# Attention's MLP: the rounded half of the gelu comes from a second ACT activation of the same PSUM bank, and DVE keeps only the subtraction

## The chip, the cores and the metric

One Trainium2 chip, one core of it. The number that counts is the device time of the kernel in microseconds, here as the median of several executions. The engines are TensorE (PE in the profile), VectorE (DVE), ScalarE (ACT), GpSimd (POOL) and SyncE (SP).

## The reference, cut to what matters

```python
x = L0_attn_x                                   # (4, 2048, 256), float32
xn = _layernorm(x)
s = _L0_attn_ref(xn, ...)                       # linear attention with a conv and an MLP
g = _silu(_L0_ffn_ref(xn, ...))                 # a second block: attention, router, 16 experts
return x + s * g

# in _L0_attn_ref, for each of the 4 x 2048 rows:
attn = layer_norm(attn + local, lna_g, lna_b)
h = gelu(attn @ W1 + b1, approximate=False) @ W2 + b2    # W1: 256 x 1024, W2: 1024 x 256
return attn + h + x
```

The change touches only what lies between the two matrix products of this MLP, the gelu of a 2048 x 1024 array for each of four batches.

## The kernel before, in words

Products in full float32 precision are made of three products of a faster type (float32r). Each operand is split into a high part, which is the value rounded to that type, and a low part, which is the value less the high part. `split_product` (lines 126 to 128) issues high x high, high x low and low x high. So every activation that feeds such a product must exist twice, here as `gel_s = (gel_hi, gel_lo)`, each 128 x 8 x 256.

The attention is computed by `attend`, called twice, each time for two batches in a loop: first with `scatters=True` (beside it, rows are scattered to the experts' buffers by POOL's indirect DMAs, `buf_d<-lt`), and after the experts' stage with `scatters=False` (beside it, the experts' rows are gathered, `job_picked<-h_d`, mixed by DVE and joined with attention's result). I call these the scatter batches and the gather batches. A batch has 16 tiles of 128 rows (`BT`). In its last loop, over `i in range(BT + 6)`, every engine works through the same software pipeline, each in its own order, and they meet only through semaphores:

- step i of PE: the numerator (line 1346) of tile i, the transpose (1358) of tile i-1, the conv (1367, 1370) of tile i-3, the transpose (1380) of tile i-4; then, at even i from 6 on, the MLP's first product for a pair of tiles (`PAIR = 2`), and at odd i from 7 on the second product for the same pair (1402 and `split_product`, twice 25 matmuls);
- the first product has 8 chunks f of 128 hidden columns (`F_CHUNKS`), 6 matmuls of 128x256 each. Chunks 0 and 1 go to PSUM bank 0, 2 and 3 to bank 1, 4 and 5 to bank 0 again, 6 and 7 to bank 1. Chunk 4 waits for the gelu of chunk 1, chunk 6 for that of chunk 3 (`gel_made`);
- step i of ACT: the normalisation (1211, `tk<-bank,cnorm`), the copies after the transposes (1226, 1234), and at even i the 8 gelus (1247). A gelu starts when both chunks of its bank are there. It writes `gel[:, f % 4]`, four slots of `tk`. Between chunks 3 and 4 ACT runs one normalisation (`norm_attention`), which waits for POOL's `cnorm` (lines 1060 to 1063);
- DVE, at even i: for each chunk a copy that rounds (1600, `gel_hi<-tk`) and a subtraction (1602, `gel_lo<-tk,gel_hi`); then, in the gather batches, the mixing of two jobs (1424 to 1428);
- the second product waits for all 8 splits of its pair (`gel_split`), before its first matmul, line 1402;
- POOL: four tiny operations for each normalisation (1060 to 1063), two indirect DMAs (1082 or 1085), two 128x256 operations on SBUF (1119, 1120).

There are 8 pairs to a batch and 32 in all.

Of the kernel before, what the change touches and what calls it, by code (L numbers as in the profile page):

```python
# [25 lines left out]
ACT = mybir.ActivationFunctionType  # L26
AX_X = mybir.AxisListType.X

P = 128
# [4 lines left out]
BT = NB // P  # L34
# [97 lines left out]
def build(nc, a, out):  # L132
    nc.disable_value_cache = True
    ctx = ExitStack()
    with ctx:
# [6 lines left out]
        bank = [ctx.enter_context(nc.psum_tensor(f"bank{i}", [P, 512], F32)) for i in range(8)]  # L142
# [717 lines left out]
        def attend(first, scatters):  # L860

            JOBS = SCATTERS if scatters else 2 * BT
            with ExitStack() as mem:
# [104 lines left out]
                with nc.Block() as block:  # L968
# [163 lines left out]
                    def _(act):  # L1132
                        with act.Fori(0, 2) as h:
# [84 lines left out]
                            for i in range(BT + 6):  # L1218
                                if 0 <= i - 4 < BT and not amid_hidden(i - 1):
                                    norm_attention(i - 4)  # L1220
                                k = i - 1
                                if 0 <= k < BT:
                                    act.wait_ge(attn_turned, b * BT + k + 1)
                                    if k == 0:
                                        act.wait_ge(score_done, b * 2 + 2)
                                    act.activation(attnt[:, :, 2 + k * P:2 + (k + 1) * P],
                                                   bank[4][:, 0:E].rearrange("p (j c) -> p j c", j=HALVES), ACT.Copy).then_inc(attnt_made, 1)
                                k = i - 4
                                if 0 <= k < BT:
                                    g, r = k // PAIR, k % PAIR  # L1230
                                    act.wait_ge(an_turned, b * BT + k + 1)
                                    if r == 0 and g >= 2:
                                        act.wait_ge(up_done, b * (PAIRS_A * F_CHUNKS) + (g - 1) * F_CHUNKS)
                                    act.activation(ant_s[g % 2][0][:, :, r * P:(r + 1) * P],
                                                   bank[4][:, 0:E].rearrange("p (j c) -> p j c", j=HALVES), ACT.Copy).then_inc(ant_high, 1)
                                k = i - 5
                                if 0 <= k < BT and k % PAIR == PAIR - 1:
                                    g = k // PAIR
                                    for f in range(F_CHUNKS):
                                        at = b * (PAIRS_A * F_CHUNKS) + g * F_CHUNKS + f  # L1240
                                        if f == F_CHUNKS // 2 and amid_hidden(i):
                                            norm_attention(i - 3)
                                        if f % 2 == 0:
                                            act.wait_ge(up_done, at + 2)
                                        if g * F_CHUNKS + f >= 4:
                                            act.wait_ge(gel_split, b * (2 * PAIRS_A * F_CHUNKS) + 2 * (g * F_CHUNKS + f - 3))
                                        act.activation(gel[:, f % 4], bank[f // 2 % 2][:, f % 2 * PAIR * P:(f % 2 + 1) * PAIR * P], ACT.Gelu, bias=b1c[:, f:f + 1]).then_inc(gel_made, 1)  # L1247
                                k = i - 6
                                if 0 <= k < BT and k % PAIR == PAIR - 1:
                                    silu([own(k - 1), own(k)])  # L1250
# [3 lines left out]
                    def _(pe):  # L1254
                        with pe.Fori(0, 2) as h:
# [81 lines left out]
                            for i in range(BT + 6):  # L1337
# [45 lines left out]
                                if 0 <= k < BT and k % PAIR == PAIR - 1:  # L1383
                                    g = k // PAIR
                                    pe.wait_ge(ant_made, b * BT + k + 1)
                                    for f in range(F_CHUNKS):
                                        if f % 2 == 0 and g * F_CHUNKS + f >= 4:
                                            pe.wait_ge(gel_made, b * (PAIRS_A * F_CHUNKS) + g * F_CHUNKS + f - 2)
                                        mm = split_product(pe, bank[f // 2 % 2][:, f % 2 * PAIR * P:(f % 2 + 1) * PAIR * P],
                                                           [[w[:, j, f * P:(f + 1) * P] for w in w1_s] for j in range(HALVES)],  # L1390
                                                           [[w[:, j] for w in ant_s[g % 2]] for j in range(HALVES)])
                                        mm.then_inc(up_done, 1)
                                k = i - 6
                                if 0 <= k < BT and k % PAIR == PAIR - 1:
                                    g = k // PAIR
                                    pe.wait_ge(gel_split, b * (2 * PAIRS_A * F_CHUNKS) + 2 * (g + 1) * F_CHUNKS)
                                    for r in range(PAIR):
                                        n = g * PAIR + r
                                        if n >= 2:
                                            pe.wait_ge(s_made, b * BT + n - 1)  # L1400
                                        dst = bank[7 if n % 2 == 0 else 3][:, 0:E]
                                        pe.matmul(dst, one_rows[:], brow2[:, ROW_OUT:ROW_OUT + E], start=True, stop=False)
                                        mm = split_product(pe, dst, [[w[:, f, r * P:(r + 1) * P] for w in gel_s] for f in range(F_CHUNKS)],
                                                           [[w[:, f] for w in w2_s] for f in range(F_CHUNKS)], start=False)
                                        mm.then_inc(down_done, 1)
# [3 lines left out]
                    def _(dve):  # L1409
# [5 lines left out]
                        with dve.Fori(0, 2) as h:  # L1415
# [146 lines left out]
                            for i in range(BT + 6):  # L1562
# [29 lines left out]
                                if 0 <= k < BT and k % PAIR == PAIR - 1:  # L1592
                                    g = k // PAIR
                                    if g >= 1:
                                        dve.wait_ge(down_done, b * BT + g * PAIR)
                                    for f in range(F_CHUNKS):
                                        at = b * (2 * PAIRS_A * F_CHUNKS) + 2 * (g * F_CHUNKS + f)
                                        hi, lo = gel_s
                                        dve.wait_ge(gel_made, b * (PAIRS_A * F_CHUNKS) + g * F_CHUNKS + f + 1)
                                        dve.tensor_copy(hi[:, f], gel[:, f % 4]).then_inc(gel_split, 1)  # L1600
                                        dve.wait_ge(gel_split, at + 1)
                                        dve.tensor_tensor(lo[:, f], gel[:, f % 4], hi[:, f], ALU.subtract).then_inc(gel_split, 1)  # L1602
                                    jobs((), [own(k - 1), own(k)])
                                k = i - 6
# [201 lines left out]
```

## Time and profile before

| what | value |
|---|---|
| median of 3 executions | 2302.94 us (2302.5 to 2305.48) |
| the profiled execution's own time | 2310.01 us |
| its span, first to last instruction | 2308.2 us |
| mean granted TensorE clock over the span | 0.912 |
| busy: PE, DVE, ACT, POOL | 1897.7, 1493.7, 829.9, 930.1 us |
| L1247, the gelus | 256 times, 472 ns, 106.1 us |
| L1600, the rounding copies | 256 times, 381 ns, 97.5 us |
| L1602, the subtractions | 256 times, 518 ns, 132.5 us |

The profile is of one execution; an instruction's duration includes its latency, so that instructions that follow each other on one engine overlap, and the distance of their starts is what one costs. An idle time in brackets is that of the engine just before the instruction, with what ended it.

### The profile page before, as it was taken

What the parts mean: (1) busy time and instruction counts of PE and PEld (TensorE: products, weight loads), DVE (VectorE), ACT (ScalarE), POOL (GpSimd) and SP (SyncE); (2) the same over time, 40 slices, a digit from 0 to 9 for tenths busy, and PEclk for the clock granted to TensorE, in tenths of its full rate; (3) what the DMA queues carried; (4) which work ended last, traced back from release to release, by engine and by line L of the source; (5) the groups of instructions that cost most, each with busy time, mean ns of one, the idle gap of its engine ahead of it and who ended that gap; (6) DMA issues with size and microseconds to landing.
All of it is one profiled execution on the core that took longest, in us unless ns stands there. A gap on an engine that the chain in (4) does not pass through costs nothing. (4 is left out here: it accounts for less than half of the span.)

```text
span 2308.2 us, 43949 instructions
## 1 busy us (share of the span) xinstructions
PE 1897.7 (82%) x12647; PEld 1664.1 (72%) x12648; DVE 1493.7 (65%) x3800; ACT 829.9 (36%) x1976; POOL 930.1 (40%) x1404
## 2 busy tenths in 40 slices
PE   1777777638899878998799999999678897578888
PEld 1455555426689865898799999999455887465887
DVE  3688787744455443565588787776574677564677
ACT  2455444415433244232233333333352332352322
POOL 4344344305545355453323333220560554560553
PEclk7788888869999989999899999999788999798999
DMA  4323322111211112111344443342441122341112
GB/s 146 114 101 125 126 100 100 49 47 53 81 59 58 40 55 74 62 51 40 119 124 124 120 122 109 118 122 73 127 122 44 40 63 70 112 119 42 46 57 70
DMA packets 154822, 197.44 MB, mean 86 GB/s; under 512 B 19913, under 2 KB 140047, under 8 KB 152542
## 3 DMA queue, kind: packets, MB, share of 16 engines
q1 hardware_dynamic: 111598, 124.26, 17.6%
q0 software_dynamic: 16928, 49.43, 7.0%
q10 hardware_dynamic: 26064, 20.99, 2.7%
q8 instruction: 105, 1.72, 0.3%
q14 instruction: 127, 1.04, 0.2%
HBM read 107.34 MB, written 88.21 MB: 85 GB/s over the span
## 5 line engine op out<-in xcount | busy, mean ns | idle before, releaser
L1667 ACT ACTIVATE hid<-bank 128x512 f32<-128x512 f32 x160 | 95.8, 598 | 331.1 <-PE bank L128 326.7
L126 PE MATMUL bank<-rows_hi,up_hi 128*128 128x256 f32 x640 | 188.4, 294 | 6.1 <-POOL up_lo L1733 6.1
L128 PE MATMUL bank<-rows_hi,up_lo 128*128 128x256 f32 x640 | 181.8, 284 | 0.0
L127 PE MATMUL bank<-rows_lo,up_hi 128*128 128x256 f32 x640 | 181.7, 284 | 0.0
L128 PE MATMUL bank<-down_hi,hid_lo 128*128 128x256 f32 x640 | 181.2, 283 | 0.0
L126 PE MATMUL bank<-down_hi,hid_hi 128*128 128x256 f32 x640 | 181.1, 283 | 0.0
L127 PE MATMUL bank<-down_lo,hid_hi 128*128 128x256 f32 x640 | 181.1, 283 | 0.0
L1770 DVE TENSOR_TENSOR hid_lo<-hid,hid_hi 128x512 fp32r<-128x512 f32 x160 | 140.8, 895 | 55.1 <-ACT hid_hi L1667 53.9
L1085 POOL DMA_INDIRECT job_picked<-h_d,where x128 | 134.6, 1051 | 92.2 <-issue 24.4
L1082 POOL DMA_INDIRECT buf_d<-lt,where x128 | 131.8, 1030 | 93.1 <-issue 70.7
L1370 PE MATMUL bank<-wconv,knt 128*128 128x128 f32 x1280 | 156.3, 278 | 0.0
L1370 PEld LDWEIGHTS bank<-wconv,knt 128*128 128x128 f32 x1280 | 151.7, 195 | 0.0
L127 PE MATMUL bank<-w_lo,gel_hi 128*128 128x256 f32 x512 | 149.6, 292 | 0.0
L126 PE MATMUL bank<-w_hi,gel_hi 128*128 128x256 f32 x512 | 149.5, 292 | 0.0
L128 PE MATMUL bank<-w_hi,gel_lo 128*128 128x256 f32 x512 | 149.4, 292 | 0.0
L126 PE MATMUL bank<-ant_hi,w_hi 128*128 128x256 f32 x512 | 145.7, 285 | 0.1
L127 PE MATMUL bank<-ant_lo,w_hi 128*128 128x256 f32 x512 | 143.1, 279 | 0.0
L128 PE MATMUL bank<-ant_hi,w_lo 128*128 128x256 f32 x512 | 143.0, 279 | 0.0
L1247 ACT ACTIVATE tk<-bank,b1c 128x256 f32<-128x256 f32 x256 | 106.1, 472 | 99.8 <-PE bank L128 90.9
L1732 POOL CAST up_hi<-up_w 128x1024 fp32r<-128x1024 f32 x16 | 16.6, 1039 | 310.1 <-PE bank L128 298.1
L1602 DVE TENSOR_TENSOR gel_lo<-tk,gel_hi 128x256 fp32r<-128x256 f32 x256 | 132.5, 518 | 9.4 <-DVE gel_hi L1600 0.7
L126 PEld LDWEIGHTS bank<-rows_hi,up_hi 128*128 128x128 f32 x640 | 123.4, 193 | 6.5 <-POOL up_lo L1733 6.5
(301 smaller groups left out, 5819.6 us busy)
## 6 DMA issues: line engine op xcount, KB each, us to landing
buf_d<-zeros SPq DMA_DIRECT2D x16, 1280.0 KB, 7.7
rows_in<-buf_d SPq DMA_DIRECT2D x80, 256.0 KB, 3.1
h_d<-h ACTq DMA_DIRECT2D x80, 256.0 KB, 3.5
xa<-in_x SPq DMA_DIRECT2D x20, 512.0 KB, 5.1
x<-in_x SPq DMA_DIRECT2D x16, 512.0 KB, 5.1
after_d<-after SPq DMA_DIRECT2D x16, 512.0 KB, 3.0
ln_d<-ln SPq DMA_DIRECT2D x16, 512.0 KB, 3.3
lt<-ln_d SPq DMA_DIRECT2D x64, 128.0 KB
```

Source lines behind the costliest of these rows:

```text
L126: pe.matmul(dst, hi, mhi, start=start and i == 0, stop=False)
L127: pe.matmul(dst, hi, mlo, start=False, stop=False)
L128: mm = pe.matmul(dst, lo, mhi, start=False, stop=end)
L1082: pool.indirect_dma_start(buf_d, rows, lt[p][:], None, bounds_check=SLOTS - 1, oob_is_err=False).then_inc(scattered[p], 16)
L1085: pool.indirect_dma_start(picked[p][:, k], None, h2_d, rows).then_inc(picked_in[p], 16)
L1247: act.activation(gel[:, f % 4], bank[f // 2 % 2][:, f % 2 * PAIR * P:(f % 2 + 1) * PAIR * P], ACT.Gelu, bias=b1c[:, f:f + 1]).then_inc(gel ...
L1370: mm = pe.matmul(conv[:, j * P:(j + 1) * P], attnt[:, j, k * P + tap:k * P + tap + P], wconv[:, j, tap], start=False, stop=j == 1 and tap ...
L1602: dve.tensor_tensor(lo[:, f], gel[:, f % 4], hi[:, f], ALU.subtract).then_inc(gel_split, 1)
L1667: act.activation(dst[:, 2 * half:2 * half + 2].rearrange("p f c -> p (f c)"), bank[half][:], ACT.Gelu_apprx_tanh).then_inc(e_hid, 1)
L1732: step(pool.tensor_copy(hi[:], w[:]))
L1770: dve.tensor_tensor(lo[:, part], hid[p][:, part], hi[:, part], ALU.subtract).then_inc(hid_split, 1)
```

## The change

ACT writes the high part itself: after the gelu that goes to `gel` it runs the same gelu of the same bank again, with the float32r tile `gel_hi` as its output. DVE no longer copies and only subtracts. The counts of both semaphores are adapted, and ACT waits for the second product of the pair before (`down_done`) ahead of its first gelu, since it now overwrites `gel_hi`.

```diff
@@ ACT @@
                 if g * F_CHUNKS + f >= 4:
-                    act.wait_ge(gel_split, b * (2 * PAIRS_A * F_CHUNKS) + 2 * (g * F_CHUNKS + f - 3))
-                act.activation(gel[:, f % 4], bank[...][...], ACT.Gelu, bias=b1c[:, f:f + 1]).then_inc(gel_made, 1)
+                    act.wait_ge(gel_split, at - 3)
+                if f == 0 and g >= 1:
+                    act.wait_ge(down_done, b * BT + g * PAIR)
+                for dst in (gel[:, f % 4], gel_s[0][:, f]):
+                    act.activation(dst, bank[...][...], ACT.Gelu, bias=b1c[:, f:f + 1]).then_inc(gel_made, 1)
@@ PE, first product @@
-                    pe.wait_ge(gel_made, b * (PAIRS_A * F_CHUNKS) + g * F_CHUNKS + f - 2)
+                    pe.wait_ge(gel_made, 2 * (b * (PAIRS_A * F_CHUNKS) + g * F_CHUNKS + f - 2))
@@ PE, second product @@
-            pe.wait_ge(gel_split, b * (2 * PAIRS_A * F_CHUNKS) + 2 * (g + 1) * F_CHUNKS)
+            pe.wait_ge(gel_split, b * (PAIRS_A * F_CHUNKS) + (g + 1) * F_CHUNKS)
@@ DVE @@
-                at = b * (2 * PAIRS_A * F_CHUNKS) + 2 * (g * F_CHUNKS + f)
                 hi, lo = gel_s
-                dve.wait_ge(gel_made, b * (PAIRS_A * F_CHUNKS) + g * F_CHUNKS + f + 1)
-                dve.tensor_copy(hi[:, f], gel[:, f % 4]).then_inc(gel_split, 1)
-                dve.wait_ge(gel_split, at + 1)
+                dve.wait_ge(gel_made, 2 * (b * (PAIRS_A * F_CHUNKS) + g * F_CHUNKS + f + 1))
                 dve.tensor_tensor(lo[:, f], gel[:, f % 4], hi[:, f], ALU.subtract).then_inc(gel_split, 1)
```

## Rows read from the trace of the kernel before

**Rows 1.** PE's waits, longest first: us, times, longest; 640 to 1105 us, then 1800 to 2308

```profile
PE bank L1402 <- DVE gel_lo L1602: 17.2, 14, 3.7
...
PE bank L1402 <- DVE gel_lo L1602: 35.9, 16, 3.5
```

**Rows 2.** Groups of ACT and DVE: busy us, mean ns, idle before them

```profile
L1247 ACT ACTIVATE tk<-bank,b1c 128x256 f32<-128x256 f32 x256 | 106.1, 472 | 99.8 <-PE bank L128 90.9 <-DVE gel_lo L1602 6.6 <-issue 0.6
...
L1600 DVE CAST gel_hi<-tk 128x256 fp32r<-128x256 f32 x256 | 97.5, 381 | 44.2 <-ACT tk L1247 43.2 <-issue 0.8
```

**Rows 3.** Timeline of a scatter pair: start us, length us, engine, line, operation

```profile
701.24 0.23 POOL L1060 TENSOR_SCALAR cnorm<-cmv 128x1 f32<-128x1 f32 x1 [1.76 <-DVE cmv L1583]
...
701.90 0.84 ACT L1247 ACTIVATE tk<-bank,b1c 128x256 f32<-128x256 f32 x2 [1.03 <-PE bank L128]
...
702.69 0.19 POOL L1063 TENSOR_TENSOR cnorm<-cnorm 128x1 f32<-128x1 f32 x1 [0.18 <-POOL cnorm L1062]
...
703.32 0.84 ACT L1247 ACTIVATE tk<-bank,b1c 128x256 f32<-128x256 f32 x2 [0.57 <-PE bank L128]
...
706.86 0.84 ACT L1247 ACTIVATE tk<-bank,b1c 128x256 f32<-128x256 f32 x2 [1.29 <-PE bank L128]
...
708.89 0.38 PE L1380 MATMUL bank<-ident,tk 128*128 128x128 f32 x2
...
709.68 0.38 PE L1402 MATMUL bank<-brow,one_rows 128*128 128x256 f32 x1 [0.40 <-DVE gel_lo L1602]
```

**Rows 4.** Timeline of a gather pair, ACT, DVE, POOL and PE

```profile
1846.82 0.84 ACT L1247 ACTIVATE tk<-bank,b1c 128x256 f32<-128x256 f32 x2 [0.70 <-PE bank L128]
...
1847.86 0.57 POOL L1060 TENSOR_SCALAR cnorm<-cmv 128x1 f32<-128x1 f32 x1 [0.29 <-POOL xnb L1120]
...
1850.53 0.56 ACT L1211 ACTIVATE tk<-bank,cnorm 128x256 f32<-128x256 f32 x1 [1.46 <-POOL cnorm L1063]
1851.00 1.56 ACT L1247 ACTIVATE tk<-bank,b1c 128x256 f32<-128x256 f32 x4
...
1853.80 0.38 PE L1380 MATMUL bank<-ident,tk 128*128 128x128 f32 x2
...
1854.81 0.72 POOL L1120 TENSOR_TENSOR xnb<-xnb,tk 128x256 f32<-128x256 f32 x1
...
1854.91 0.90 DVE L1602 TENSOR_TENSOR gel_lo<-tk,gel_hi 128x256 fp32r<-128x256 f32 x1
...
1855.95 0.38 PE L1402 MATMUL bank<-brow,one_rows 128*128 128x256 f32 x1 [1.77 <-DVE gel_lo L1602]
```

**Rows 5.** Timeline of PE: a batch's first, sixth, seventh and eighth pair

```profile
672.05 0.38 PE L1380 MATMUL bank<-ident,tk 128*128 128x128 f32 x2
672.19 0.37 PE L1402 MATMUL bank<-brow,one_rows 128*128 128x256 f32 x1
...
765.66 0.38 PE L1402 MATMUL bank<-brow,one_rows 128*128 128x256 f32 x1 [1.10 <-DVE gel_lo L1602]
...
784.07 0.57 PE L1402 MATMUL bank<-brow,one_rows 128*128 128x256 f32 x1 [3.73 <-DVE gel_lo L1602]
...
799.52 0.38 PE L1402 MATMUL bank<-brow,one_rows 128*128 128x256 f32 x1 [2.17 <-DVE gel_lo L1602]
```

**Rows 6.** PE in stretches of second products: busy (instructions), granted clock, DMA

```profile
784.10:788.50 4.40, 4.40 (x25) 0.65 0.00 0
799.60:804.00 4.40, 4.40 (x26) 0.64 0.00 0
...
1094.90:1098.00 3.10, 3.10 (x26) 1.00 0.00 0
...
2243.20:2248.40 5.20, 5.20 (x25) 0.53 0.02 5
```

**Rows 7.** Timeline of ACT in the experts' stage, where both halves are activations

```profile
1204.66 0.60 ACT L1667 ACTIVATE hid<-bank 128x512 f32<-128x512 f32 x1 [3.67 <-PE bank L128]
1205.15 0.59 ACT L1667 ACTIVATE hid_hi<-bank 128x512 fp32r<-128x512 f32 x1
```

More of the change, by code:

```diff
@@ L1245, in _ @@
                                         if g * F_CHUNKS + f >= 4:
-                                            act.wait_ge(gel_split, b * (2 * PAIRS_A * F_CHUNKS) + 2 * (g * F_CHUNKS + f - 3))
-                                        act.activation(gel[:, f % 4], bank[f // 2 % 2][:, f % 2 * PAIR * P:(f % 2 + 1) * PAIR * P], ACT.Gelu, bias=b1c[:, f:f + 1]).then_inc(gel_made, 1)
+                                            act.wait_ge(gel_split, at - 3)
+                                        if f == 0 and g >= 1:
+                                            act.wait_ge(down_done, b * BT + g * PAIR)
+                                        for dst in (gel[:, f % 4], gel_s[0][:, f]):
+                                            act.activation(dst, bank[f // 2 % 2][:, f % 2 * PAIR * P:(f % 2 + 1) * PAIR * P], ACT.Gelu,
+                                                           bias=b1c[:, f:f + 1]).then_inc(gel_made, 1)
                                 k = i - 6
```

## The prediction

> **What bounds the kernel now.** I read PE's list of waits first, for the two stretches in which this MLP runs, because PE is the busiest engine (1897.7 of 2308.2 us). There its first wait is the one the change aims at: the second product (line 1402) waits for DVE's last subtraction, 17.2 us in the scatter batches and 35.9 us in the gather batches, 53.1 us over 30 of 32 pairs [rows 1]. Next the groups of the two engines [rows 2]: the copies that go are 97.5 us of DVE, the gelus 106.1 us of ACT, which waits for PE most of its idle time. Then the timelines of single pairs, since a sum of waits does not say what stands just behind them.
>
> The scatter pair [rows 3]: the banks of the first product become ready every 1.41 us (701.90, 703.32). Two gelus last 0.84 us and one 0.47, so one costs 0.37. DVE needs about 0.66 us for a chunk against PE's 0.71, just in time, until POOL's operations hold it up. PE has other work between the products and is held for only 0.40 us. The gather pair [rows 4]: ACT's normalisation starts 3.71 us after the first gelu, because POOL's four small operations end late, and chunks 4 to 7 come at once. DVE then needs 0.66 us for each, and its last subtraction takes 0.90 beside POOL's L1120. PE, whose transpose (1380) was at 1853.80, starts the second product at 1855.95. A batch's seventh and eighth pair [rows 5] have little or nothing between the products: 3.73 and 2.17 us of idle.
>
> **The change, part by part.** Times are counted from the first gelu of a pair.
>
> *ACT, 256 gelus more.* Four in a row take 1.56 us [rows 4], so one costs 0.37 and a bank 1.49, against 1.41 of PE. That a second activation of the same bank into a float32r tile costs what the first does, the experts' stage shows: 0.60 and 0.59 us, 0.49 apart [rows 7]. The last of a bank's four gelus ends at 1.59 and 3.08. The 95 us of additional ACT time are not the cost; the cost is what PE waits for.
>
> The Trainium skill ("ScalarE: Activation LUTs", What ACT_TABLE_LOAD costs) gives 280 ns + 0.833 ns an element for an activation with a pointer bias, and 93 ns of overlap back to back. It would make the length 0.49 and the distance 0.40 where the rows have 0.47 and 0.37; by it a pair would lose 0.2 to 0.4 us more than below, and the sum would be some 7 us smaller.
>
> *PE, first product.* Chunk 4 may start when the gelus of chunks 0 and 1, now two each, are written: 1.59 + 0.09 = 1.68 instead of 1.04 (banks ready at 0 and 1.41, less the 0.37 from a bank's last matmul to the gelu). Chunk 6: 3.08 + 0.09 = 3.17 instead of 2.45. The first product ends 0.72 us later in every pair. The 0.09 is my choice for gelu to matmul; it moves the sum by as much per pair.
>
> *ACT, last banks.* The normalisation comes after chunk 3, at 2.98 if POOL is ready; third bank at max(2.98 + 0.47, 1.68 + 1.41 + 0.37) = 3.46; fourth at 4.95, last gelu ends at 4.95 + 1.59 = 6.54. DVE's subtraction (0.43) ends at 7.0, the second product can start at 7.1. In scatter pairs the last bank sometimes comes 0.7 us late even now (706.86 for 706.14 expected, [rows 3]); then 7.85.
>
> *DVE* loses the copy and one wait on itself per chunk, 0.23 to 0.29 us beyond the subtraction's 0.43; it has time to spare (0.43 in 0.74) and adds only the last subtraction and a stop beside POOL, up to 0.5 us (0.90 less 0.43, [rows 4]).
>
> *POOL.* L1060 takes 0.57 beside the copies [rows 4] and 0.23 alone, the chain to L1063's end 1.64 us [rows 3]. From 1847.86 this would end at 2.7 instead of 3.5, in time for 2.98. If subtractions alone hold POOL as long, it stays at 3.7 and the last gelu at 7.3.
>
 The 0.90 us beside L1120 agree; so this hold-up stays after the change, and the sentence speaks against counting the copies' whole time as won.
>
> *The additional wait* of ACT for `down_done` costs nothing: PE issues the first product of a pair after the second product of the one before, and ACT waits for the first product anyway. The ring of four slots needs the subtraction of four chunks earlier, 3 us back. Behind both waits on ACT stand the normalisation and the copies; line 1226 moves to about 6.8 (7.6 if POOL is late), PE's 1380 needs it at 7.7.
>
> Now by kind of pair. From transpose to second product without a wait there are 0.14 us [rows 5].
> - Scatter, first pair, 2 of them: no wait to give back (672.05 to 672.19), +0.75 each: +1.5.
> - Scatter, second to fifth, 8: 1380 at 6.99 moves to 7.71, the product to 7.85; now it is 7.78 [rows 3]. +0.07 each: +0.6.
> - Sixth pair of three batches (1.10 us idle, product at 7.78 [rows 5]): limited by the last subtraction, 7.1 to 7.85, I take 7.5: -0.9.
> - Gather, 11 pairs: idle 35.9 - 2x3.5 (seventh) - 2x2.2 (eighth) - 1.1 (a sixth) = 23.4, 2.1 each, and 0.25 more from start to start. 2.4 less 0.72 would be 1.65 each; 1380 then allows 7.85, the subtraction beside POOL 7.9 to 8.3. The pair of [rows 4] goes from 9.13 to about 8.1. I take -1.15 each: -12.6. Bounds: -0.4 (POOL's chain and stops unchanged) to -1.65.
> - Seventh pair, 4: at 8.07 now (the gather ones 7.87), afterwards 7.1 to 7.85. -0.45 each: -1.8.
> - Eighth pair, 4: nothing hides ACT; product at 6.30 now, then 7.1: +0.83 each: +3.3, and the next batch or the end waits for it.
>
> The sum is -9.9 us.
>
> *The clock.* After the longer waits TensorE runs at 1.2 instead of 2.4 GHz for a time: the 25 matmuls take 4.4 us at a granted 0.65 and 3.1 at 1.00 [rows 6]. There are seven such stretches in the 32 pairs, 1.3 to 2.1 us dearer each, 10.5 in all: the four seventh pairs (3.5 to 3.7 us idle), two gather pairs, and one of four eighth pairs (2.17 idle; 0.64 at 799.6, but 1.00 at 1094.9). Afterwards the two gather pairs wait under 1.2 us and should stay fast (-3.6); the seventh pairs wait about 2.4, between the eighth pairs' 2.17, of which one in four is slow, and 3.5, all slow: a gain of 0 to -5.6, I take little, -0.6. Together -4.
>
> **The sum and the time.** -9.9 - 4 = -14 us. The profiled execution would go from 2310.0 to 2296; it is 7 us above the median of the runs, so the median from 2302.9 to 2289. About 0.2%, 4.6 us, is what a measurement can tell from no change.
>
> **Rivals.**
> 1. *The clock gives nothing back.* Other waits fall into bad moments, as the eighth pair's now do. Then -9.9: 2293.
> 2. *POOL stays DVE's limit in the gather batches.* For it: 0.90 us of a subtraction beside L1120; against: one subtraction per 0.74 us leaves it room. 11 x -0.4 instead of -12.6, clock -2: -3.7, 2299, inside what can't be told.
> 3. *Slower: the pauses in the first product lower the clock.* Each pair now gets a pause of 0.64 us before chunk 4. For it: a clock that fell after 2.17 us of idle in one pair of four. Against: 0.4 to 1.1 us of idle beside a full clock in the scatter batches. At 1.4 us a time ten of 32 pairs use up the 14 us, from fourteen on it is slower by over 0.2%. All 32: 45 us dearer, 2334; half of them, 2297 + 14 = about 2311.
> 4. *ACT as the bound, slower too.* A bank's four gelus take 1.49 us against PE's 1.41, so every hundredth on a gelu counts. If two gelus with different outputs did not overlap at all (0.47 each, the upper bound from [rows 2]), the banks would come free at 1.97 and 3.85 and the second product at 8.65: +0.9 in eleven scatter and sixth pairs, +1.6 in two, +0.6 in four, +2.3 in four, only -0.5 in eleven; +19 instead of -9.9, some 2.9 us for each 0.01, 2318 in all. It decides from 0.42 on (no gain), and from 0.44 on it is slower by over 0.2%. Against it: 0.49 between the two of 0.60 us in [rows 7]. A little of it, 0.40, gives 2298.
> 5. *The change does nothing*, because PE is bound elsewhere in the gather batches. Against it: there the wait at 1402 is the only one on DVE's splits, and 1380 stood 2 us before it.
>
> **How the numbers follow.** Forecast 0.52, rival 1 0.24, rivals 2 and 5 together 0.12, rival 3 0.06, rival 4 0.06. Faster by over 0.2% are the first two, half of rivals 2 and 3 (where they hold in part): 0.84; slower is a third of rivals 3 and 4: 0.04; within, the rest: 0.12. The range goes from the gather pairs' full 1.65 with all of the clock's gain in seventh pairs (-9.9 - 5.5 - 3.6 - 5.6 = -24.6; less than one in ten below 2281, -22) to rival 2: 2299.
>
> **What would show it.** L1600 is gone and the second gelu is 256 more at 472 ns. Four gelus of a bank take 1.56 us. PE waits for ACT (`gel_hi`) before chunk 4, some 0.5 us in every pair, a wait not seen before. The wait at 1402 falls from 53 to under 25 us, what is left lies in seventh and eighth pairs. L1060 in gather pairs goes from 0.57 towards 0.24. Gather pairs' period falls from 20.3 to 19.2 us; scatter pairs' stays at 18.8. Wrong would be: a normalisation in gather pairs still 3.7 us after the first gelu; subtractions of 0.9 just ahead of 1402; or more than seven stretches at the lower clock.

## The result, and the profile after

The changed kernel takes 2297.7 us in the median of 20 executions, the kernel before, beside it on the same chips, 2305.7 us, also of 20. The ratio is 0.9966 (95% interval 0.9953 to 0.9979), so the change is worth 8 us, between 5 and 11. Single executions of one kernel differ by more than that (2289 to 2307 after), which is why the sizes below come from the lengths of stretches and not from the two spans. The profiled execution after took 2295.32 us with a span of 2293.6.

The page after, its engines first. An activation's duration includes its latency, so ACT's busy time counts overlaps.

```profile
PE 1898.3 (83%) x12647; PEld 1660.9 (72%) x12648; DVE 1414.8 (62%) x3544; ACT 916.1 (40%) x2232; POOL 930.8 (41%) x1404
```

Groups of instructions (mean ns of one, then the idle time before), and PE's list of waits over the whole run and then for 640 to 1105 us, the scatter batches:

```profile
L1250 ACT ACTIVATE gel_hi<-bank,b1c 128x256 fp32r<-128x256 f32 x256 | 125.0, 488 | 0.0
L1250 ACT ACTIVATE tk<-bank,b1c 128x256 f32<-128x256 f32 x256 | 124.0, 484 | 58.4 <-PE bank L128 58.3
...
L1603 DVE TENSOR_TENSOR gel_lo<-tk,gel_hi 128x256 fp32r<-128x256 f32 x256 | 133.4, 529 | 120.3 <-ACT gel_hi L1250 116.2 <-ACT tk L1250 3.3
```

```profile
PE bank L1406 <- DVE gel_lo L1603: 24.1, 20, 2.8
...
PE bank L126 <- ACT gel_hi L1250: 14.3, 32, 0.7
...
PE bank L1406 <- DVE gel_lo L1603: 8.8, 4, 2.3
...
PE bank L126 <- ACT gel_hi L1250: 7.3, 16, 0.7
```

PE's wait for the subtractions, 53.1 us before [rows 1], is 24.1 now. 14.3 us of new wait stand in each pair's first product, ahead of chunk 4, 32 times. These two rows alone would give 15 us, and the kernel gained 8: a wait that shrinks where the next one stands close behind it is not time won. In the scatter batches the first fell from 17.2 to 8.8, the second took 7.3, and the distance from one batch's first gelu to the next one's did not change (295.12 us before, 295.33 after).

The same gather pair as in [rows 4], now from timelines of DVE, POOL, ACT and PE (start, length in us). It begins with the last subtraction of the pair before it, because this turned out to be the place to start from:

```profile
1832.93 0.94 DVE L1603 TENSOR_TENSOR gel_lo<-tk,gel_hi 128x256 fp32r<-128x256 f32 x1
1833.80 0.82 DVE L1428 TENSOR_SCALAR job_picked<-job_picked,gate 128x256 f32<-128x256 f32 x1
...
1838.96 0.18 DVE L1587 BATCH_NORM_AGGREGATE cmv<-cstats 128x2 f32<-128x6 f32 x1
...
1851.37 1.80 DVE L1603 TENSOR_TENSOR gel_lo<-tk,gel_hi 128x256 fp32r<-128x256 f32 x2 [0.30 <-ACT gel_hi L1250]
```

```profile
1839.33 0.24 POOL L1060 TENSOR_SCALAR cnorm<-cmv 128x1 f32<-128x1 f32 x1 [4.87 <-DVE cmv L1587]
...
1842.23 1.19 POOL L1085 DMA_INDIRECT job_picked<-h_d,where  x1 [0.97 <-POOL cnorm L1063]
1843.72 0.96 POOL L1085 DMA_INDIRECT job_picked<-h_d,where  x1 [0.30 <-issue]
1844.71 0.75 POOL L1119 TENSOR_TENSOR tk<-tk,ga_row 128x256 f32<-128x256 f32 x1
1845.54 0.74 POOL L1120 TENSOR_TENSOR xnb<-xnb,tk 128x256 f32<-128x256 f32 x1
1846.57 0.24 POOL L1060 TENSOR_SCALAR cnorm<-cmv 128x1 f32<-128x1 f32 x1 [0.29 <-POOL xnb L1120]
...
1848.18 0.19 POOL L1063 TENSOR_TENSOR cnorm<-cnorm 128x1 f32<-128x1 f32 x1 [0.18 <-POOL cnorm L1062]
...
1851.92 0.96 POOL L1119 TENSOR_TENSOR tk<-tk,ga_row 128x256 f32<-128x256 f32 x1
```

```profile
1845.15 0.47 ACT L1250 ACTIVATE tk<-bank,b1c 128x256 f32<-128x256 f32 x1 [1.12 <-PE bank L128]
...
1847.65 0.52 ACT L1250 ACTIVATE gel_hi<-bank,b1c 128x256 fp32r<-128x256 f32 x1
1848.58 0.57 ACT L1211 ACTIVATE tk<-bank,cnorm 128x256 f32<-128x256 f32 x1 [0.41 <-POOL cnorm L1063]
...
1851.54 0.52 ACT L1250 ACTIVATE gel_hi<-bank,b1c 128x256 fp32r<-128x256 f32 x1
```

```profile
1846.77 0.39 PE L126 MATMUL bank<-ant_hi,w_hi 128*128 128x256 f32 x1 [0.42 <-ACT gel_hi L1250]
...
1852.73 0.38 PE L1384 MATMUL bank<-ident,tk 128*128 128x128 f32 x2
1853.31 0.38 PE L1406 MATMUL bank<-brow,one_rows 128*128 128x256 f32 x1 [0.20 <-DVE gel_lo L1603]
```

The second product starts 8.16 us after the pair's first gelu (1853.31 less 1845.15), 9.13 before. ACT's last gelu ends at 6.91. The subtractions that follow it end at 8.02, 1.11 later, since the last two take 1.80 us together beside POOL's L1119 at 1851.92; where POOL is quiet, in the scatter batches, the last one ends 0.46 after the last gelu.

**A loop without PE.** From here on I use four distances, read from such timelines in every gather pair: (a) from the end of the last subtraction of a pair to POOL's first small operation (L1060) of the next one; DVE's mixing of two jobs and the first statistics lie in it; (b) from that L1060 to the L1060 of the pair's second step, in which POOL works without a pause; (c) from there to ACT's normalisation; (d) from there to the end of the pair's last subtraction, with which it begins anew. Neither of PE's two products is in it, and yet the four add up to the period of the pair:

| kernel, the same pair (microseconds) | a | b | c | d | period |
|---|---|---|---|---|---|
| before | 4.98 | 7.24 | 2.67 | 5.28 | 20.16 |
| after | 5.46 | 7.23 | 2.01 | 4.59 | 19.29 |

The rows of before in which its pair's a begins and ends, with DVE's next operation between them:

```profile
1834.75 0.90 DVE L1602 TENSOR_TENSOR gel_lo<-tk,gel_hi 128x256 fp32r<-128x256 f32 x1
1835.57 0.34 DVE L1424 TENSOR_SCALAR job_picked<-job_picked,gate 128x256 f32<-128x256 f32 x1
...
1840.63 0.24 POOL L1060 TENSOR_SCALAR cnorm<-cmv 128x1 f32<-128x1 f32 x1 [5.26 <-DVE cmv L1583]
```

So 0.66 us went from c and 0.69 from d, and 0.48 came back in a: the last subtraction now lies on POOL's two large operations in such a way that DVE's next operation, L1428, falls on them as well and takes 0.82 us. Its like in the same pair of before, L1424, took 0.34. In the fourth pair of each gather batch a is 5.81, and the gain is 0.55 instead of 0.87. That c became shorter because DVE's copies are gone is not shown: with the additional gelus and all the copies (an experiment below) it is 2.06 in the same pair.

**The clock.** PE's second products after some waits (busy, granted clock):

```profile
785.30:789.90 4.60, 4.54 (x26) 0.65 0.00 0
1080.60:1083.80 3.20, 3.11 (x26) 1.00 0.00 0
1930.00:1934.70 4.70, 4.61 (x26) 0.64 0.15 43
1946.40:1951.20 4.80, 4.67 (x26) 0.64 0.02 5
2226.90:2231.70 4.80, 4.70 (x26) 0.64 0.02 5
```

Six of the 32 pairs still have a stretch in which TensorE ran at 1.2 instead of 2.4 GHz, worth 8.7 us by the length of their first 25 matmuls; before there were seven, worth 10.5.

**The added wait.** The last matmul of a pair's second chunk and its first gelu, before and then after:

```profile
701.51 0.28 PE L128 MATMUL bank<-ant_hi,w_lo 128*128 128x256 f32 x1
701.90 0.48 ACT L1247 ACTIVATE tk<-bank,b1c 128x256 f32<-128x256 f32 x1 [1.03 <-PE bank L128]
```

```profile
704.03 0.28 PE L128 MATMUL bank<-ant_hi,w_lo 128*128 128x256 f32 x1
704.51 0.48 ACT L1250 ACTIVATE tk<-bank,b1c 128x256 f32<-128x256 f32 x1 [1.11 <-PE bank L128]
```

The distance of the two starts is 0.39 us before and 0.48 after (in gather pairs 0.41 and 0.49). It is 0.48 to 0.50 in every experiment below too, with copies or without (except a scatter batch's fifth pair with two gelus for each chunk, 0.75), and all of them keep ACT's wait for `down_done`; a batch's first pair has no such wait in the code, and there it is 0.59 to 0.60 before and after. No run takes out this wait alone, but every pair that has it shows the longer distance, and what it waits for has ended some 5 us before. So I put it at 0.08 us in each of 28 pairs, 2.3 in all, which no wait in PE's list shows.

The four batches, each from its first gelu to its last second product, took 138.8, 137.6, 149.6 and 150.2 us before and 138.0, 136.5, 145.9 and 148.4 after: 7.4 us, which agrees with the measured 8. Another 6.3 us by which the two profiled executions differ lie between the last pair of the third batch and the first of the fourth (204.4 us before, 198.1 after from first gelu to first gelu), where no instruction was changed; the medians of 20 executions, 8 us apart, do not show them, and in the profiles of the experiments this stretch takes 195.4 to 204.2 us.

### The profile page after: what moved, and what is told of

The parts are those of the page before. It is cut to its first block and busy times, and to the rows that moved or that the text cites. A ratio compares the mean times of both kernels' runs of the same rounds, so it can differ in the third digit from the quotient of the medians.

```text
span 2293.6 us, 43721 instructions
## 1 busy us (share of the span) xinstructions
PE 1898.3 (83%) x12647; PEld 1660.9 (72%) x12648; DVE 1414.8 (62%) x3544; ACT 916.1 (40%) x2232; POOL 930.8 (41%) x1404
## 5 line engine op out<-in xcount | busy, mean ns | idle before, releaser
L126 PE MATMUL bank<-ant_hi,w_hi 128*128 128x256 f32 x512 | 150.6, 294 | 14.3 <-ACT gel_hi L1250 14.3
L1250 ACT ACTIVATE tk<-bank,b1c 128x256 f32<-128x256 f32 x256 | 124.0, 484 | 58.4 <-PE bank L128 58.3
L1733 POOL CAST up_hi<-up_w 128x1024 fp32r<-128x1024 f32 x16 | 17.2, 1075 | 308.7 <-PE bank L128 298.3
```

The source lines that it names most:

```text
L126: pe.matmul(dst, hi, mhi, start=start and i == 0, stop=False)
L1250: act.activation(dst, bank[f // 2 % 2][:, f % 2 * PAIR * P:(f % 2 + 1) * PAIR * P], ACT.Gelu, bias=b1c[:, f:f + 1]).then_inc(gel_made, 1)
```

## The experiments

All kernels were timed beside the kernel before. Ratios are to it. They were made from the changed kernel, so those called "before" and the one with the additional gelus have ACT's added wait too, and by it some 2.3 us that the kernel before does not have.

| run | time, us | ratio (95%) | batches, us |
|---|---|---|---|
| the change | 2297.7 | 0.9966 (0.9953 to 0.9979) | 138.0, 136.5, 145.9, 148.4 |
| scatter batches alone | 2302.8 | 0.9991 (0.9973 to 1.0008) | |
| gather batches alone | 2295.2 | 0.9966 (0.9949 to 0.9983) | |
| every second chunk by ACT | 2289.0 | 0.994 (0.9916 to 0.9963) | 135.5, 135.4, 142.1, 145.1 |
| the additional gelus without the relief | 2314.0 | 1.0039 (1.0022 to 1.0057) | 143.2, 142.3, 150.8, 152.2 |
| the change, POOL lighter (gain left out) | 2279.3 | 0.9913 (0.9882 to 0.9944) | 136.5, 138.0, 136.5, 138.8 |
| before, POOL lighter (gain left out) | 2271.0 | 0.9857 (0.9826 to 0.9889) | 132.9, 132.9, 138.6, 140.2 |
| the change, residual later on POOL | 2299.4 | 0.9971 (0.9951 to 0.9991) | |
| every second chunk, residual later | 2299.7 | 0.998 (0.9965 to 0.9996) | |
| before, gain moved to DVE | 2290.7 | 0.9932 (0.991 to 0.9955) | 133.7, 134.8, 140.4, 142.6 |
| the change, gain moved to DVE | 2294.1 | 0.996 (0.9937 to 0.9982) | 138.2, 137.9, 139.1, 140.5 |
| every second chunk, gain moved to DVE | 2273.1 | 0.9871 (0.9844 to 0.9897) | 132.3, 133.8, 136.9, 138.6 |

**Where the gain is: one of the two kinds of batch alone.** A set `BY_ACT` says for which chunks ACT writes the high part; for the others DVE copies, as before. The counts on both semaphores follow from it.

```diff
+BY_ACT = (0, 1, 2, 3, 4, 5, 6, 7) if scatters else ()      # scatter batches alone
+BY_ACT = () if scatters else (0, 1, 2, 3, 4, 5, 6, 7)      # gather batches alone
-for dst in (gel[:, f % 4], gel_s[0][:, f]):
+for dst in (gel[:, f % 4], gel_s[0][:, f])[:2 if f in BY_ACT else 1]:
...
+if f not in BY_ACT:
+    dve.tensor_copy(hi[:, f], gel[:, f % 4]).then_inc(gel_split, 1)
...
```

> The change in the two scatter batches alone, the old split in the gather batches. If the terms of the sum for first to eighth pairs hold as the changed kernel's trace shows them (+0.75 in 2, 0 to +0.04 in 8, -0.7 in 2, -1.0 in 2, +0.75 in 2), the scatter batches gain 0 to 2 us besides the clock: ratio 0.999 to 1.000. If the change's gain were spread over all batches alike: 0.998.

> The change in the two gather batches alone. The gather pairs gained 0.5 to 1.0 us each in the changed kernel's trace, 8 us together, the eighth pairs lost 0.75 each: 5 to 8 us in all, ratio 0.9965 to 0.998, about the whole of what the change gave. If the gain were spread over all batches alike: 0.998, and as much in e2.

The gather batches alone give the whole ratio of the change, the scatter batches alone nothing that can be told (2302.8 against 2304.0). In the scatter batches two things cancel, as the sum had it: product at 7.77 us where 7.68 to 7.90 was, first and eighth pair 0.75 later, sixth and seventh earlier.

**How much of it ACT should do: every second chunk.**

```diff
+BY_ACT = (1, 3, 5, 7)
```

> ACT writes the high part by a second gelu for the odd chunks only, DVE copies it for the even ones. Theory A (what ACT's second gelus cost is the pause of the first product before chunk 4 and the later last bank): a bank then needs three gelus, 1.12 us, less than PE's 1.41, so the pause goes; the second product of the second to fifth scatter pair starts 7.1 us after the first gelu instead of 7.77, of the first pair at 7.0, of the eighth at about 6.1 instead of 7.05. In all 10 to 17 us under the changed kernel, ratio to the kernel before 0.989 to 0.993. Theory B (DVE's load is the point, ACT's is free): half of DVE's relief is given up, so it lies between the kernel before and the changed one, ratio about 0.998.

2289.0, better than the full change. Each bank then has three gelus instead of four, so PE's pause before chunk 4 is gone and the scatter pairs' period is 18.44 us (18.85 in the change, 18.8 before); the eighth pair's product starts at 6.26 instead of 7.05. In the gather batches c is longer than in the change (2.34), but d is shorter, 4.23. The batches are 10.7 us shorter together than the change's. By the ratios it is 6 us, with intervals that overlap, and a little less than I had expected: the second to fifth scatter pair's product starts at 7.36 and not at 7.1.

**What the additional gelus cost by themselves.** The kernel before, with its copies, its subtractions and a second gelu of the same bank into a spare slot of `tk` that nobody reads.

```diff
-for dst in (gel[:, f % 4], gel_s[0][:, f]):
+for dst in (gel[:, f % 4], tk[:, 9 + f % 4]):
```

> The kernel before (DVE copies and subtracts) with ACT's second gelu of every chunk added, written to a slot of tk that nobody reads; PE waits for both, DVE for the first. It is the change's cost without its relief. If the up stage's pause is the cost as I had it: PE idles about 0.45 us before chunk 4 in all 32 pairs, the first pair of a scatter batch loses 0.75, the second to fifth about 0.1 to 0.5, the gather pairs up to 0.5, the eighth little, because DVE is late there anyway: 4 to 14 us slower than before, ratio 1.002 to 1.006. If ACT's work lay wholly beside other work: 1.000.

7 us slower than before by the medians, 9 by the ratio. PE's list of waits, whole run:

```profile
PE bank L1424 <- DVE gel_lo L1624: 38.3, 28, 3.4
...
PE bank L126 <- ACT tk L1268: 14.1, 32, 0.7
```

The pause before chunk 4 is there with the same 14 us as in the change. So this wait is the gelus' and not something of the split, and it is paid in every pair. Most of the loss lies in the scatter batches, 9.1 of the 12.3 us by which the four batches are longer. The gather batches show something else. POOL's first small operation, its last one and ACT's normalisation in the pair of the table above, here with all of DVE's copies:

```profile
1856.48 0.42 POOL L1078 TENSOR_SCALAR cnorm<-cmv 128x1 f32<-128x1 f32 x1 [0.29 <-POOL xnb L1138]
...
1858.13 0.19 POOL L1081 TENSOR_TENSOR cnorm<-cnorm 128x1 f32<-128x1 f32 x1 [0.18 <-POOL cnorm L1080]
```

```profile
1858.54 0.56 ACT L1229 ACTIVATE tk<-bank,cnorm 128x256 f32<-128x256 f32 x1
```

c is 2.06 instead of 2.67, and the period 19.63 instead of 20.16, though DVE copies as much as before. Over the eleven gather pairs the second product starts 2.4 us earlier than in the kernel before, of the 8.2 us that the change gives there. So c depends on how POOL's operations fall on DVE's, and not only on how many of them there are; why they fall better here was not tested.

**What holds the gather pairs: less work for POOL.** In both kernels the multiplication by the gain (L1119) is done on one column alone, and the gain is left out of the residual. b should lose what L1119 loses.

```diff
-step(pool.tensor_tensor(gained, an[i % 2], ga_row[:], ALU.mult))
-step(pool.tensor_tensor(xnb[:, i], xnb[:, i], gained, ALU.add))
+step(pool.tensor_tensor(gained[:, 0:1], an[i % 2][:, 0:1], ga_row[:, 0:1], ALU.mult))
+step(pool.tensor_tensor(xnb[:, i], xnb[:, i], an[i % 2], ALU.add))
```

> The changed kernel, but POOL's multiplication by the gain (L1119, 0.8 us a step) works on one column instead of 256, and the addition takes the ungained values: the gain is left out of the residual. Theory 1 (in the gather batches a pair is bound by a loop over POOL: normalisation's small operations, two gathers, two residual operations, then ACT's normalisation, gelus 4 to 7, DVE): the small operations (L1060) start right after DVE's statistics instead of 0.3 us behind L1120, gather pairs fall from 19.3 to 20.0 us to PE's 18.8 or 18.9, the waits of the second product in gather pairs one to five go to about zero; 5 to 8 us under the changed kernel. Theory 2 (only the stop of the last subtraction beside L1120 counts): it still stops, at most 0.3 us a gather pair less, 0 to 3 us in all.

> The kernel before, POOL's multiplication on one column (the gain left out of the residual). Theory 1 (POOL's operations of a step, one after the other, are the loop that binds the gather pairs, before the change too): L1060 starts at the statistics, the normalisation 2.1 instead of 3.7 us after the first gelu, gather pairs fall from 20.3 to about 19 us; 12 to 20 us faster than before although DVE keeps its copies, ratio 0.991 to 0.995. Theory 2 (DVE's copies are what binds them): 0 to 5 us.

POOL in the changed kernel with less work, both L1078 (the L1060 of the other kernels) of one pair:

```profile
1835.88 0.24 POOL L1078 TENSOR_SCALAR cnorm<-cmv 128x1 f32<-128x1 f32 x1 [5.27 <-DVE cmv L1605]
...
1841.36 0.20 POOL L1137 TENSOR_TENSOR tk<-tk,ga_row 128x1 f32<-128x1 f32 x1
1841.64 0.73 POOL L1138 TENSOR_TENSOR xnb<-xnb,tk 128x256 f32<-128x256 f32 x1
1842.66 0.24 POOL L1078 TENSOR_SCALAR cnorm<-cmv 128x1 f32<-128x1 f32 x1 [0.29 <-POOL xnb L1138]
```

And in the kernel before with less work, the second of a pair's two:

```profile
1832.38 0.63 POOL L1078 TENSOR_SCALAR cnorm<-cmv 128x1 f32<-128x1 f32 x1 [0.29 <-POOL xnb L1138]
```

b falls to 6.78 in the change (1835.88 to 1842.66) and to 6.68 in before. In the change the loop is then as fast as PE's own period in the scatter batches (18.56 to 19.16 against 18.85), the gather pairs' product starts at 7.7 to 7.9, and another 18 us are gone, where I had expected 5 to 8. In before it is worth 33 us by the ratio, where I had expected 12 to 20: in the period of the gather pair 0.56 by b, 1.50 by d (3.78 instead of 5.28, as the last subtractions no longer fall on L1119), less 0.48 by a. c, which I had expected to fall, is as long as ever (2.76), with 0.63 us for an operation of 128x1 beside the copies. Less work on POOL is worth four times what the change gave, a third of it in the scatter batches (132.9 twice, from 138.8 and 137.6), where the second product then starts at 7.05 instead of 7.78. With less work on POOL the change looks like a loss, 2279 with it and 2271 without it, though these are four executions each and the two intervals touch. The batches say where: with it the scatter batches are 8.7 us longer (the pause before chunk 4), the gather batches 3.5 shorter.

**Only the order of POOL's work.** If it were the collision with the last subtractions alone, it would be enough to run the residual (L1119, L1120) a step later, behind the next small operations.

```diff
+if not scatters and i >= 1:
+    residual(i - 1)          # behind the small operations, ahead of the indirect DMAs
...
-step(pool.tensor_tensor(gained, an[i % 2], ga_row[:], ALU.mult))
-step(pool.tensor_tensor(xnb[:, i], xnb[:, i], gained, ALU.add))
```

> The changed kernel, in the gather batches POOL runs the two residual operations of step i after the small operations of step i+1, ahead of the gathers, with all its work kept. Theory 1: no stop of DVE's last subtraction (the residual falls beside the first chunks), L1060 starts up to 1 us earlier; gather pairs 18.8 to 19.2 us, 4 to 10 us under the changed kernel, ratio to before 0.992 to 0.995. Theory 2': POOL's sum of work in a step is the bound whatever its order; only the local stop goes, 0 to 3 us.

> Odd chunks' high parts by ACT, and the residual deferred as in e7. If the two gains add: scatter pairs 18.4 us as in e1, gather pairs 18.5 to 18.9; ratio to before 0.987 to 0.991. If POOL's sum of work bounds the gather pairs: as e1, 0.993 to 0.995.

The collision went away (d 3.94 instead of 4.59), and nothing was won: 2299.4, and 2299.7 with every second chunk, which is 10 us more than without the new order and missed both of my expectations. The timelines of POOL and DVE of the first show what took its place:

```profile
1841.01 0.24 POOL L1078 TENSOR_SCALAR cnorm<-cmv 128x1 f32<-128x1 f32 x1 [5.86 <-DVE cmv L1613]
...
1845.90 1.08 POOL L1103 DMA_INDIRECT job_picked<-h_d,where  x1 [0.89 <-DVE job_x L1474]
1847.28 0.96 POOL L1103 DMA_INDIRECT job_picked<-h_d,where  x1 [0.30 <-DVE cmv L1613]
1848.31 0.24 POOL L1078 TENSOR_SCALAR cnorm<-cmv 128x1 f32<-128x1 f32 x1
```

```profile
1857.64 0.35 DVE L1454 TENSOR_SCALAR job_picked<-job_picked,gate 128x256 f32<-128x256 f32 x1 [1.88 <-DMA job_picked<-h_d,where]
```

b is 7.30 (one residual is still in it, only the other one), and the indirect DMAs go out later, so that DVE waits 1.88 us for their rows and a grows to 6.6 to 7.0. So this run shows that the new order is no gain, but not what the collision alone is worth: it brought a wait of its own.

**The gain on DVE, with everything computed.** DVE has time right after `ant_lo`; it takes the multiplication, with two buffers.

```diff
+dve.tensor_tensor(gained[k % 2], an[k % 2], ga_row[:], ALU.mult).then_inc(gain_made, 1)
...
-step(pool.tensor_tensor(gained, an[i % 2], ga_row[:], ALU.mult))
-step(pool.tensor_tensor(xnb[:, i], xnb[:, i], gained, ALU.add))
+pool.wait_ge(gain_made, b * BT + i + 1)
+pool.tensor_tensor(xnb[:, i], xnb[:, i], gained[i % 2], ALU.add).then_inc(res_step, 1)
...
```

> The kernel before with its own split (DVE copies and subtracts), but the multiplication by the gain moves from POOL to DVE, behind the subtraction of ant_lo, into one of two buffers; POOL only adds. All of the reference is computed. Theory 1 (POOL's chain binds the gather pairs): POOL's step gets 0.8 us shorter, DVE's 0.4 us longer; 8 to 20 us faster than before, ratio 0.991 to 0.996, without any second gelu. Rival (DVE's load binds): no gain or a loss, 1.000 to 1.003.

> Second gelu for the odd chunks, DVE's copy for the even ones, and the gain on DVE. If the relief of POOL and that of DVE add: gather pairs 18.5 to 19 us, ratio 0.984 to 0.989, the fastest so far that computes everything. If POOL's relief makes DVE's unnecessary: as e9.

> The changed kernel (second gelu for all chunks) and the gain on DVE. The gather pairs should reach PE's 18.85 as in e4, the pause before chunk 4 stays: ratio 0.990 to 0.993, slower than e10 and no faster than e9.

| kernel (microseconds) | a | b | c | d | period |
|---|---|---|---|---|---|
| before, gain on DVE | 6.93 | 6.49 | 2.34 | 3.77 | 19.52 |
| every second chunk, gain on DVE | 7.08 | 6.49 | 2.15 | 3.21 | 18.94 |

Both b and d fall, and a grows, here for another reason than in the run before. POOL in the kernel before with the gain on DVE:

```profile
1841.78 0.72 POOL L1136 TENSOR_TENSOR xnb<-xnb,tk 128x256 f32<-128x256 f32 x1 [6.68 <-DVE tk L1613]
1842.59 0.28 POOL L1078 TENSOR_SCALAR cnorm<-cmv 128x1 f32<-128x1 f32 x1
```

POOL's addition waits for DVE's multiplication (L1613), and L1078, which stands behind it in POOL's order, starts 1.6 us after DVE's statistics are there (1840.99) and not at once. DVE does not wait for a DMA in this pair; with every second chunk by ACT it does, for 0.57 us. On the kernel before that alone gives 13 us by the medians, more than the change. With every second chunk by ACT it is 2273.1, 31 us under the kernel before and 22 (by the ratios) to 25 (by the medians) under the changed one, with all of the reference computed: the best version found. The two reliefs add: 0.7% from the gain, 0.6% from every second chunk, 1.3% together. Part of that lies in the scatter batches, which this edit also changes (132.3 and 133.8, from 138.8 and 137.6). PE's waits in its whole run and from 1795 to 1960 us, the first gather batch:

```profile
PE bank L1422 <- DVE gel_lo L1625: 15.1, 8, 2.0
...
PE bank L1422 <- DVE gel_lo L1625: 4.0, 2, 2.0
```

What is left is eight waits in the seventh and eighth pairs. With all chunks by ACT it is 2294.1, worse than my 0.990 to 0.993: its gather batches are 2 us longer each than with every second chunk, its scatter batches 4 to 6.

## Why the prediction was right or wrong

The direction was right and the time lies in the range; the size was too large, 14 us forecast and 8 measured.

**The step that failed: POOL, and with it the gather pairs' term, -12.6 us.** The step said: from 1847.86 POOL's chain "would end at 2.7 instead of 3.5, in time for 2.98". The small operations did become shorter in this pair (L1060 from 0.57 to 0.24, the four with their gaps from 2.67 to 2.01 us with ACT's start), though in others L1060 takes 0.42 to 0.47 beside the subtractions alone, and the additional gelus gave nearly the same 2.06 with the copies in place. But I left their start where it was relative to the first gelu. In the changed pair L1060 starts 1.42 us after the first gelu, 1.04 before, and the normalisation at 3.43 (1848.58 less 1845.15) instead of 2.98. In other pairs it starts at 3.4 to 4.2, and at 5.7 in the fifth pair of the last batch, which was late before as well (5.84). POOL's start hangs on the loop a, b, c, d and not on PE's first product; as PE's part became earlier, POOL's seemed later. The second product came 0.53 to 0.99 us earlier in a pair, 0.75 in the mean, 8.2 us over eleven pairs instead of 12.6: 4.4 are missing, the largest part of the missing 6. That POOL is what holds them is shown by the lighter POOL (pairs at 7.7 to 7.9 at once). How much of POOL's part is the length of its chain, and how much the collision with the last subtractions, stays open.

The stop beside POOL was in the forecast with "up to 0.5". It is 0.65 (1.11 after the last gelu where 0.46 is undisturbed), since it hits two subtractions, and then L1428, which I had not counted. The Trainium skill ("SBUF — State Buffer", Who interferes with whom) says that a DVE operation with two SBUF inputs contends with POOL operations that read SBUF; the trace agrees for the subtraction. L1428, with one input of that size, took 0.82 instead of 0.34 us there.

**A second step that failed: the added wait, put at nothing.** The text said that ACT's wait for `down_done` "costs nothing", because ACT waits for the first product anyway. What it waits for is long done, and still the first gelu starts 0.08 us later behind PE in 28 pairs: 2.3 us that no term had.

**Rival 2** (POOL stays DVE's limit in the gather batches) was thus half right: in its mechanism more than the forecast, in its size (-0.4 a pair, 2299) less. I had argued against it with DVE's room between two subtractions, which did not matter here: it is the last subtraction that the product waits for.

**ACT's cost was right.** The last gelu of a pair ends at 6.45 us in the scatter batches (forecast 6.54), PE stands before chunk 4 in each of the 32 pairs (14.3 us, 0.45 each; "some 0.5"). The distance of two gelus is 0.36 (1845.15 to 1847.65 for seven), which was 0.37 in the forecast. The Trainium skill ("ScalarE: Activation LUTs", What ACT_TABLE_LOAD costs) has figures from which I estimated 0.40, by which the sum would have been 7 us smaller; the trace does not agree with it, and that this sum would have been near the result is an accident. Rival 4 fell with it, and rival 3 too: after these pauses the first product keeps its pace, and the last gelu ends at 6.45 in nearly all scatter pairs.

**The other terms.** First pairs +1.5 forecast and +1.5 measured (product at 7.77, from 7.00). Scatter pairs +0.6 and about 0. Sixth pairs -0.9 and -1.4 (7.09 in two of them, 7.80 in the third). Seventh pairs -1.8 and -2.2. Eighth pairs +3.3 and +3.0 (7.05, from 6.30). With the gather pairs' -8.2 the sum of the measured terms is -7.3, where -9.9 was forecast. The added wait takes 2.3 of it back, the clock gives some 2 more, and that makes the 7.4 us by which the four batches became shorter.

**The clock, -4 us, stays open.** In the two profiles it gave -1.8 by these stretches and -2.4 by the length of all second products. Of the two gather pairs that were to become fast one did; the other is slow as before though PE now waits only 0.4 us just ahead of it (2226.9, clock 0.64; 1.8 us more just before that, ahead of line 1384). One of the two scatter batches' seventh pairs became fast and the other not, after the same wait of 2.06 us. And two of four eighth pairs have such a stretch, which were one of four. Over the profiles of these kernels the time lost in such stretches went from 3.0 us (the change with POOL lighter) to 11.2 (the additional gelus). So a part of a few microseconds can't be told from one execution of each, and rival 1 (the clock gives nothing, 2293) can't be told from the forecast in this either.

**Of the things to look for**: L1600 gone, 256 gelus more, the new wait, 24.1 for "under 25", 0.24 for L1060 in this pair, and scatter pairs at 18.8 were as forecast. The gather pairs' period was to be 19.2 and is 19.3 to 20.0. "A normalisation in gather pairs still 3.7 us after the first gelu" was named as a sign that the forecast is wrong, and 3.4 to 4.2 was found; "subtractions of 0.9 just ahead of" the second product was another, and the last two take 1.80 together.

## What to carry to other kernels

When stages of a pipeline wait for each other over several engines, look for the loop: start at an operation, follow what it really waits for into the next period, and see whether you come back to it without the busiest engine. Then a saving counts only by what it takes from the loop's terms, and an engine that is busy 41% of the time can hold the one that is busy 83%. And when a change shifts one engine's work, do not hold the others' starts fixed against the nearest event, but against what releases them. A wait that never blocks belongs in the sum too, where it stands between two engines that wait for each other.

Splitting a job between two engines is not all or nothing. Here the second gelu is cheap for every second chunk and dear for each (the first pair's product starts at 7.36 and at 7.77, from 7.00), because PE may fill a bank again only when all the gelus of its first two chunks are written: with four of them it stands 0.45 us in each pair, with three not at all.

## What the runs showed of the hardware that I had not expected

- An operation of 128x1 on POOL (L1060) that takes 0.23 us undisturbed took 0.29 to 0.57 us, 0.47 in the mean of 11, beside DVE's copies and subtractions in the kernel before, and 0.24 to 0.47, 0.35 in the mean of 12, beside the subtractions alone in the changed one. With copies and additional gelus it was 0.41 in the mean of 12. So both kinds can hold POOL up, and how long depends on how they fall on each other.
- With an added semaphore wait of ACT, for a product that had ended some 5 us before, ACT's next activation came 0.08 us later (0.48 instead of 0.39 behind the start of PE's matmul) in each of 28 pairs.
- The same wait of PE, 2.06 us ahead of the second product of a seventh pair, was followed by a granted clock of 0.65 in one batch and of 1.00 in the next (785.3 and 1080.6), with the same instructions before it. In one gather pair it was 0.64 after only 0.4 us just ahead of the product, with another wait of 1.8 us just before, ahead of line 1384.
- Of gelus that follow each other directly, each appears longer than the last, 0.47 to 0.52 us over eight, while their distance stays at 0.36. The mean duration (472 to 484 and 488 ns) thus rose without anything costing more.
